# Attention with post-norm and an fp8 feed-forward: the attention output normalised with features on the partitions and moved by DMA to the projection, six stack loads a group

### What is the reference?

```python
qkv = sn_dense(batch, W_qkv, u_qkv, sigma_qkv)        # x @ (sigma_param / sigma * W)
q, k, v = (split_heads(t) for t in jnp.split(qkv, 3, axis=-1))
att = jnp.einsum('bhqd,bhkd->bhqk', q, k) * scale
att = jnp.where(causal == 0, big_neg, att)
x_a = jnp.einsum('bhqk,bhkd->bhqd', jax.nn.softmax(att, axis=-1), v)
x_a = sn_dense(x_a.transpose(0, 2, 1, 3).reshape(b, n, d), W_proj, u_proj, sigma_proj)
x = _layernorm(x + x_a)
x_q = jnp.clip(x / input_scale, -448, 448).astype(float8_e4m3fn).astype(x.dtype) * input_scale
out = _layernorm(x + (jnp.einsum('bsi,oi->bso', x_q, weight_fp8 * weight_scale) + bias))
```

### What does the change do?

The output of a group and half stays with features on the partitions. The sums (4 partitions of 512) are spread by DMA to 128 partitions of 16, DVE takes the reciprocals, one DMA stores them in DRAM and another loads them back broadcast over each head's 32 partitions, POOL multiplies a_out_t by them in place, and four DMAs (one a head) move the rows to the tile that the projection reads, now double buffered by sequence. The events of this path are laid after fixed steps of the group's 12, by the table NORMALISE (step: kind, group offset, half). Both sets of transposes, the ACT copy, and the store and load of the output are gone. The q and k columns of the weights are reordered so that a partition's four heads lie together in DRAM; the stacks are loaded by 6 DMAs a group instead of 12, and the shift rows by 3 instead of 4. The slots of projection and finish are 42 instead of 46 in a full sequence and stand in another order; the last chain of a sequence is carried into the next one.

```diff
                     for part in range(2):
                         nc.vector.tensor_scalar(
-                            W["qk"][:, c, :, part * GD:(part + 1) * GD],
-                            qkv_raw[:, c, part * D:(part + 1) * D].rearrange("p (g d) -> p g d", g=NG),
+                            W["qk"][:, c, :, part * GD:(part + 1) * GD].rearrange("p g (d h) -> p g d h", h=HG),
+                            qkv_raw[:, c, part * D:(part + 1) * D].rearrange("p (g h d) -> p g d h", g=NG, h=HG),
...
 
 
+NORMALISE = {9: [("sum_move", 0, 1)], 0: [("inverse", -1, 1)],
+             1: [("sum_move", -1, 0), ("inv_store", -1, 1)], 2: [("inv_load", -1, 1)],
+             3: [("inverse", -1, 0)], 4: [("normalise", -1, 1), ("inv_store", -1, 0)], 6: [("o_move", -1, 1), ("inv_load", -1, 0)],
+             8: [("normalise", -1, 0)], 10: [("o_move", -1, 0)]}
 def diagonal(s):
     c, kt = STEPS[s]
     return kt >= HT * c
@@ -313,9 +319,7 @@
     out = [Event("max", 1, i, 0, MAXIMA[i][2] * (MAXIMA[i][4] + 100) / 960, M_BANK) for i in range(len(MAXIMA))]
     out[0].first = out[MAXIMA_LATE].first = True
     out.insert(MAXIMA_LATE + 6, Event("shift", 1, 1, 0, 0.3, M_BANK))
-    out.insert(MAXIMA_LATE + 3, Event("out", 0, 1, 0, 0.9, M_BANK))
     out.insert(14, Event("shift", 0, 0, 0, 0.3, M_BANK))
-    out.insert(8, Event("out", -1, 0, 0, 0.9, M_BANK))
...
@@ -371,9 +368,9 @@
                     for c in range(2):
                         if behind == LAST[c]:
                             out.append(Event("evacuate", u + du, c))
-                            evacuated_at[u + du, c] = len(out)
                 steps_spent += 4 * cols / 2400 + 0.2
         out.append(Event("gap", u, 1))
+        out += [Event(kind, u + du, c) for kind, du, c in NORMALISE.get(s, ()) if not (first and du < 0)]
         steps_spent += BETWEEN
     steps_spent = steps_cost + 1
...
@@ -404,10 +401,10 @@
         pe = Event("p_qk", ahead, i, h, 0.95, fills)
         slots.append([pe, Event("p_hi", ahead, i, h, needs=pe), Event("p_left", ahead, i, h, needs=pe),
                       Event("p_mid", ahead, i, h, needs=pe), Event("p_lo", ahead, i, h)])
-    slots[-1].append(Event("p_store_qk", ahead, 0, h))
     for t in range(HT):
         pe = Event("p_v", ahead, t, h, 0.95, fills)
         slots.append([pe, Event("p_v_copy", ahead, t, h, needs=pe)])
+    slots[-3].append(Event("p_store_qk", ahead, 0, h))
     slots[-1].append(Event("p_store_v", ahead, 0, h, needs=pe))
     slots[-1].append(Event("p_load", ahead + 1, 0, h, needs=pe))
...
     front, back = [], []
-    for c in range(KC):
-        pe = Event("f_ot", ahead, c, h, 0.55, fills)
-        front.append([pe, ev("f_ot_copy", c, pe)])
-    ot_last = pe
-    front[-1].append(ev("f_load_o", 0, pe))
     adds = []
     for t in range(HT):
-        pe = Event("f_pj", ahead, t, h, 0.95, fills, needs=ot_last)
+        pe = Event("f_pj", ahead, t, h, 0.95, fills)
         front.append([pe, ev("f_add1", t, pe)])
         adds.append(pe)
...
     middle = [
         [ev("f_stats1", HT - 1, adds[-1])],
-        [ev("f_aggr1"), ev("f_norm1")],
-        [],
+        [ev("f_aggr1")],
+        [ev("f_norm1")],
         [ev("f_x1", 0), ev("f_x1", 1)],
...
-def full_script(p_ahead, f_ahead, fills):
+def full_script(p_ahead, f_ahead, fills, carried):
 
 
     p0, p1 = (project_items(p_ahead, h, fills) for h in range(2))
     front0, middle0, back0, after0 = finish_items(f_ahead, 0, fills)
     front1, middle1, back1, after1 = finish_items(f_ahead, 1, fills)
-    slots = front0 + p0[:8] + front1[:2] + back0 + front1[2:] + p0[8:] + p1[:8] + back1 + p1[8:]
-    mid0_at, mid1_at = len(front0), len(front0) + 8 + 2 + len(back0) + 4
-    after0_at = len(front0) + 8 + 2 + len(back0)
-    after1_at = mid1_at + 12 + len(back1)
-    beside(slots, (middle0, mid0_at), (after0, after0_at), (middle1, mid1_at), (after1, after1_at))
-    slots[len(slots) - 7].append(Event("f_load", f_ahead + 1, 0, 0, needs=front1[-1][0]))
-    return slots
+    slots = front0 + p0 + back0 + front1 + p1 + back1
+    mid0_at, after0_at = len(front0), len(front0 + p0 + back0)
+    mid1_at = after0_at + len(front1)
+    beside(slots, (carried, 0), (middle0, mid0_at), (after0, after0_at), (middle1, mid1_at))
+    slots[-3].append(Event("f_load", f_ahead + 1, 0, 0, needs=front1[-1][0]))
+    return slots, after1
+def one_batch_back(chain):
+    return [[replace(e, u=e.u - 1) for e in events] for events in chain]
...
 def load_stacks(eng, S, T, b, g):
 
     buf = (NG * b + g) % STACKS
-    for r in range(len(Q_PARTS)):
-        rows = slice(r * HD, (r + 1) * HD)
-        for stack, part, first in ((T["k_stack"], K_PARTS[r], GD), (T["q_stack"], Q_PARTS[r], 0)):
-            src = S["qk"][bass.ds(b, 1), g, part, first:first + GD, :]
-            eng.dma_start(stack[buf][rows, :, :], src.rearrange("a (h d) n -> (a d) h n", h=HG)
-                          ).then_inc(T["stack_loaded"][buf], 16)
+    q_stack, k_stack, loaded = T["q_stack"][buf], T["k_stack"][buf], T["stack_loaded"][buf]
+    row = 0
+    for part in range(3):
+        parts = 3 - part
+        rows = slice(row, row + parts * HD)
+        k_rows = S["qk"][b, g, 0:parts, GD:P, :].rearrange("t (d h) n -> t d (h n)", h=HG)
+        eng.dma_start(k_stack[rows, :, :], k_rows).then_inc(loaded, 16)
+        q_rows = S["qk"][b, g, part, 0:GD, :].rearrange("(d h) n -> d (h n)", h=HG)
+        eng.dma_start(q_stack[rows, :, :], q_rows.unsqueeze(0).to_broadcast([parts, HD, HG * N])
+                      ).then_inc(loaded, 16)
...
                         sp.wait_ge(free[job.bank], job.after)
+                        stack = q_stack[(NG * it + u) % STACKS]
+                        for part in range(3):
+                            sp.dma_start(stack[ROWS + part:ROWS + part + 1, :, x * HALF:(x + 1) * HALF],
+                                         shift_t[x][part:3 * HG:3, :]).then_inc(shift_loaded[x], 16)
+                    group = NG * it + u
+                    if e.kind == "sum_move":
+                        sp.wait_ge(evacuated, 2 * group + 1 - x + 1)
+                        wait_past(sp, inv_ready, 2 * group - x)
+                        sp.dma_start(sums[x][:], out_t[x][HD:P:2 * HD, :]).then_inc(sums_moved[x], 16)
+                    if e.kind == "inv_store":
+                        sp.wait_ge(inv_ready, 2 * group + 1 - x + 1)
+                        sp.dma_start(S["inv"][group, x].rearrange("(p f) -> p f", p=P), inv_sum[x][:]
+                                     ).then_inc(inv_stored[x], 16)
+                    if e.kind == "inv_load":
+                        sp.wait_ge(inv_stored[x], 16 * (group + 1))
+                        wait_past(sp, normalised, 2 * group - x)
+                        rows = S["inv"][group, x].rearrange("(h n) -> h n", h=HG).unsqueeze(1)
+                        sp.dma_start(inv_wide[x][:], rows.to_broadcast([HG, 2 * HD, HALF])).then_inc(inv_loaded[x], 16)
+                    if e.kind == "o_move":
+                        sp.wait_ge(normalised, 2 * group + 1 - x + 1)
+                        to_batch, g = group // NG, group % NG
+                        if to_batch >= 2:
+                            sp.wait_ge(x1_ready, HT * 2 * (to_batch - 1) + HT)
                         for head in range(HG):
-                            sp.dma_start(q_stack[(NG * it + u) % STACKS][ROWS:STACK, head, x * HALF:(x + 1) * HALF],
-                                         shift_t[x][3 * head:3 * head + 3, :]).then_inc(shift_loaded[x], 16)
-                    if e.kind == "out":
-                        sp.wait_ge(free[job.bank], job.after)
-                        g = u % NG
-                        dst = S["out"][bass.ds(it + u // NG, 1), x, :, :, g * GD:(g + 1) * GD]
-                        sp.dma_start(dst.rearrange("a p t n -> (a p) t n"),
-                                     out_n[x][:].rearrange("p t h d -> p t (h d)")).then_inc(out_stored[x], 16)
+                            row = g % 2 * GD + head * HD
+                            sp.dma_start(f_o_t[to_batch % 2][row:row + HD, g // 2, x * HALF:(x + 1) * HALF],
+                                         out_t[x][32 * head:32 * head + HD, :]).then_inc(o_moved[x], 16)
...
-                    if e.kind == "out":
-                        pe.wait_ge(evacuated, 2 * group + 1 - x + 1)
-                        for t in range(HT):
-                            last = nc.tensor.transpose(into[:, t * P:(t + 1) * P], out_t[x][:, t * P:(t + 1) * P],
-                                                       W["ident"][:])
-                        last.then_inc(full, 1)
...
                                                     start=c == 0, stop=c == KC - 1)
                         last.then_inc(full, 1)
-                    if e.kind == "f_ot":
+                    if e.kind == "f_pj":
+                        b, at = it + u, (1 - h) * HALF + x * P
                         if x == 0:
```

(113 more changed lines are left out.)

### What did one profiled run look like?

The page is one execution under the profiler, slowest core; times in us unless marked ns, Lnnn a source line. Parts: engine busy times, 40 slices in busy tenths (PEclk is TensorE's granted clock), DMA queues, the critical chain, the costliest instruction groups (busy, mean ns, idle before and its releaser), DMA issues.

```text
span 2608.1 us, 51150 instructions
## 1 busy us (share of the span) xinstructions
PE 2454.3 (94%) x16660; PEld 1207.0 (46%) x16660; DVE 2041.9 (78%) x6823; ACT 1855.4 (71%) x4292; POOL 983.9 (38%) x1810
## 2 busy tenths in 40 slices
PE   4499999999999999999999999999999999999994
PEld 3244444444444445444444444444444444443333
DVE  2477788788888888888888888888888888888753
ACT  3177777777777777777777777777777777777672
POOL 1122244443334434334443433444343344424243
PEclk8899999999999999999999999999999999999996
DMA  2656545645664664566466456546646654655301
GB/s 87 132 108 107 119 90 118 131 81 126 112 123 92 121 131 78 128 114 121 92 123 131 76 129 114 117 92 127 129 74 133 108 122 92 120 99 74 77 16 61
DMA packets 258137, 275.33 MB, mean 106 GB/s; under 512 B 87248, under 2 KB 187856, under 8 KB 257872
## 3 DMA queue, kind: packets, MB, share of 16 engines
q1 hardware_dynamic: 257872, 272.06, 53.4%
HBM read 169.74 MB, written 100.66 MB: 104 GB/s over the span
## 4 chain that ended last, share of the span: by engine, by line
PE 66%; DVE 14%; ACT 7%; POOL 5%; issue 3%; DMA 2%; SPq 0%; ACTq 0%; DVEq 0%; POOLq 0%
PE a_pv L848 16%; PE a_s L829 16%; PE a_bank L861 13%; PE a_bank L886 6%; DVE a_masked L1025 5%; PE a_bank L906 4%; PE a_bank L891 4%; ACT a_probs L946 3%; PE a_bank L924 3%; DVE p_left L1063 2%; DVE a_row_part L1030 2%; POOL f_xq L1189 2%; PE a_bank L877 2%; POOL f_scaled L1185 2%; PE a_bank L870 1%
## 5 line engine op out<-in xcount | busy, mean ns | idle before, releaser
L946 ACT ACTIVATE a_probs<-a_s 128x512 f32<-128x512 f32 (+3 forms) x3072 | 1404.7, 494 | 446.1 <-PE a_s L829 422.8
L1025 DVE CUSTOM_DVE_ANT_0 a_masked<-a_bank,w_causal 128x128 f32<-128x128 f32 (+3 forms) x2048 | 901.4, 485 | 159.5 <-PE a_bank L861 156.9
L829 PE MATMUL a_s<-a_q,a_k 99*128 99x512 bf16 (+3 forms) x3072 | 992.9, 331 | 21.7 <-ACT a_probs L946 19.1
L861 PE MATMUL a_bank<-a_k,a_q 96*128 96x512 bf16 (+3 forms) x3072 | 790.1, 327 | 33.8 <-DMA a_q<-scratch_qk 22.6
L1030 DVE TENSOR_REDUCE a_row_part<-a_bank 128x1 f32<-128x512 f32 x1024 | 667.8, 683 | 131.3 <-PE a_bank L861 127.0
L1133 POOL TENSOR_SCALAR_AFFINE_SELECT a_probs<-a_probs 128x512 f32<-128x512 f32 x512 | 325.1, 635 | 898.1 <-ACT a_probs L946 898.1
L848 PE MATMUL a_pv<-a_probs,a_v 128*32 128x512 f32 (+3 forms) x6144 | 656.7, 499 | 5.2 <-POOL a_probs L1133 5.2
L829 PEld LDWEIGHTS a_s<-a_q,a_k 99*128 99x128 bf16 x3072 | 289.5, 97 | 645.6 <-ACT a_probs L946 476.3
L861 PEld LDWEIGHTS a_bank<-a_k,a_q 96*128 96x128 bf16 x3072 | 289.4, 98 | 228.2 <-issue 25.2
L886 PE MATMUL a_bank<-p_xt,w_qk 128*128 128x256 f32 x1024 | 274.7, 393 | 30.9 <-DVE p_left L1063 20.0
L1161 POOL TENSOR_TENSOR p_parts<-p_left,p_parts 128x256 bf16<-128x256 f32 x256 | 174.5, 683 | 307.7 <-ACT p_parts L963 307.6
(11 more groups left out here) (92 smaller groups left out, 1877.6 us busy)
## 6 DMA issues: line engine op xcount, KB each, us to landing
scratch_qk<-p_parts SPq DMA_DIRECT2D x96, 512.0 KB, 5.9
a_k<-scratch_qk SPq DMA_DIRECT2D x384, 128.0 KB, 6.7
a_q<-scratch_qk SPq DMA_DIRECT2D x384, 128.0 KB, 7.2
p_xt<-batch_transposed SPq DMA_DIRECT2D x32, 512.0 KB, 5.1
scratch_v<-p_v SPq DMA_DIRECT2D x32, 512.0 KB, 3.4
a_vin<-scratch_v SPq DMA_DIRECT2D x64, 256.0 KB, 9.6
scratch_out<-a_out_n SPq DMA_DIRECT2D x128, 128.0 KB, 2.6
f_x<-L_attn_batch SPq DMA_DIRECT2D x32, 512.0 KB, 4.1
```

Source lines behind the costliest of these rows:

```text
L829: nc.tensor.matmul(s_ps[(HG * s + h) % S_BANKS][:, 0:cols], k_stack[buf][0:STACK, h, kt * P:(kt + 1) * P], q_stack[buf][0:STACK, h, first: ...
L861: last = nc.tensor.matmul(into[:, i * n:(i + 1) * n], q_stack[buf][0:ROWS, h0 + i, qt * P:(qt + 1) * P], k_stack[buf][0:ROWS, h0 + i, k0:k ...
L946: nc.scalar.activation(probs[s % PROBS][:, h, 0:cols], s_ps[(HG * s + h) % S_BANKS][:, 0:cols], ACT.Exp, scale=SCALE).then_inc(exp_done, 1)
L1025: last = nc.vector.tensor_tensor_reduce(out=masked[job.bank][:, i * cols:(i + 1) * cols], in0=from_bank[:, i * cols:(i + 1) * cols], in1=W ...
```

### How fast was the old version?

| | before |
|---|---|
| time, median of 3 (us) | 2618.22 (2613.65 to 2622.58) |
| profiled execution, its own time (us) | 2609.78 |
| span of the profile (us) | 2608.1 |
| granted TensorE clock, mean | 0.978 |
| TensorE busy | 2454.3 us, 94%, 16660 matmuls |
| VectorE (DVE) busy | 2041.9 us, 78%, 6823 instructions |
| ScalarE (ACT) busy | 1855.4 us, 71%, 4292 instructions |
| GpSimd (POOL) busy | 983.9 us, 38%, 1810 instructions |
| DMA | 275.33 MB, 258137 packets, 106 GB/s |

### What did the forecast say?

The prediction took TensorE to set the pace, with 66% of the chain and busy for 94% of the span. It summed 2618 - 89 + 18 = 2547 us, less a few us to 2543, range 2490 to 2625.

### What happened to the run time?

The kernel now needs 33.7% more time.

The changed kernel takes 3503.07 us (median of 4, 3481.71 to 3517.02) against 2619.78 us of the kernel before beside it: a ratio of 1.337, interval 1.329 to 1.345. It is a third slower, far outside the range of the prediction.

What follows compares the result with a forecast made beforehand.

Steps and rivals of the forecast that it cites:

- The stack loads "may give a few us back": Larger runs of bytes in the stack loads, with wider spacing of finish chains, lower the forecast from 2547 to 2543 us.
- Hops, and the longer tail, 10 us: Five DMA hops' waits ahead of shift moves and stack loads in SyncE's queue, plus a longer final tail, cost 10 us.
- The gain, 89 us: Transposes off TensorE, multiply off DVE and copy off ACT, weighted by chain shares: 78 + 8 + 3 = 89 us saved.
- POOL's multiplies, 8 us: 128 added multiplies, 163 us of POOL's busy time, cost 8 us at POOL's 5% of the chain.
- The way to end slower, about 2750 us, with 0.13 for any slower end: A multiply's broadcast load behind stack loads holds select, then TensorE, about 2 us per half, 256 us; slower chance 0.13.

### Why was the prediction wrong?

The main cause: the six new stack loads copy 3, 2 or 1 parts each with the part as the outermost dimension, so that most of their bytes go over a few of the 16 DMA engines. While they run and the core stands, the DMA is 0.15 busy, the time of 2.4 engines, with three packets under way in nearly all of a stretch of 9 us, and the last load of a group lands after 23.3 us instead of 9.6. The DMA of the sums is issued right behind them; DVE, which takes the reciprocals of the sums, waits for it 866.4 us in total, 13.8 us in each of 63 waits, about one in each of the 64 groups, and TensorE waits 760.1 us for DVE. With the same bytes in twelve loads that have 16 rows outermost, and nothing else changed, the kernel took 2723 us instead of 3503: 780 of the 883 us lost. With only the narrow loads put into the kernel before, it took 3226 us instead of 2615.

Point by point:

- **The stack loads "may give a few us back".** This is the step that failed, and it had no row behind it. Larger runs of bytes were counted as a small gain, and the loads' own time was put at nothing; that the outermost dimension had gone from 16 to 3 or 2 in four of the six was not read from the diff. The term is 780 us of loss in the changed kernel, and 611 us in the kernel before. Larger rows by themselves are worth nothing here: the kernel before, with its twelve loads given 16 rows of 8 KB instead of 64 pieces of 2 KB, took 2617.55 us, ratio 1.0004 (0.9993 to 1.0016).
- **Hops, and the longer tail, 10 us.** The hops are the DMAs that carry the sums and their inverses from one place to the next. Far too small: even with the twelve wide loads it is 167 us (2723.03 us with the whole path, 2555.91 with POOL's multiplies alone; the 31.6 us of reciprocals on DVE are in the difference too). The prediction gave the hops a group of 12 steps, saw them ahead of the stack loads in the queue, and did not follow which of them stand behind. The lower half's sums are issued just behind the loads of a group: in one such place of the trace with wide loads 7.4 us pass while the loads are issued and 8.4 us until the sums land, and DVE waits 153.1 us for sums over the run. That this place is what costs the 167 us was not shown: with the loads issued after step 2 or step 6 of the group instead of at its begin the wait for the sums fell to 12.0 us, but the kernel took 3156 and 3267 us, while TensorE waited 436.0 and 423.5 us for the shift rows behind them (the row maxima, which DMAs of 4 KB move into the stack that the scores are computed from). What the hops cost without loads in front of them stays open.
- **The gain, 89 us.** The terms as rounded give 89, unrounded 88. Right in kind, too large by a third: with transposes, copy and multiply gone, wide loads and no normalising path (the division by the sums is left out) the kernel took 2550.11 us, 67 us less than before. TensorE's busy time fell by 71.1 us there, not by the 117.8 us that the groups of transposes had. The work taken off DVE and ACT is in the 67 us too, with the reciprocals, which the change keeps; the moves of the output rows and the new order of the slots were not taken apart from it.
- **POOL's multiplies, 8 us.** Right as far as it was measured: put back alone, with nothing to wait for by DMA, their 163.9 us of busy time cost 5.8 us, which the runs, 8 to 9 us apart among themselves, do not tell from nothing.
- **The way to end slower, about 2750 us, with 0.13 for any slower end.** The mechanism was near: a short DMA of the path stands behind the stack loads. But it was put at about 2 us in each of 128 halves, for the inverses ahead of POOL; it was the sums ahead of DVE, once a group, at 13.8 us. POOL waits 244.2 us for the inverses, but TensorE waits only 6.1 us for POOL's selects.

TensorE's mean granted clock fell from 0.978 to 0.862, and the rows show it to go with the stalls: in a stall from 1552 to 1568 us of its span it is 1.00 (2.4 GHz) in the 5 us in which TensorE stops, 0.52 in the next 5 us and 0.50 (1.2 GHz) in the two after that, in the last of which TensorE works again. With wide loads the clock is 0.959, and the same 15892 matmuls keep TensorE busy for 2436.0 us instead of 2529.5: 93.5 of the 780 us are this, the others idle time.

### What carries over to other kernels?

When a DMA is rewritten to copy more at once, look at what its outermost dimension has become, on both sides; a leading dimension of copies or parts can leave most DMA engines without work (0.15 busy here), and in the profile this reads as a core that stands while the DMA share is low too. A hand-off by DMA cost here what stood in front of it in its queue: 25.6 us for 8 KB behind the six loads and 8.4 us behind the twelve, where a move of the output rows, 32 KB, lands after 2.0 us. So list, for each short DMA, the large ones issued before it, and who waits. Moving the large ones elsewhere only helps if nothing short stands behind them there.

### What did the runs show of the hardware?

The narrow loads (the six of the change) were slow but spent little DMA engine time; the wide ones are the twelve of 16 rows of 8 KB that carry the same bytes. The queue's share times the span is 0.281 x 3495.6 = 982 us of all 16 engines in the changed kernel and 0.534 x 2722.2 = 1454 us with wide loads, for the same 291 MB. From 1555 to 1560 us of the changed kernel, in a stall, the DMA moved 60 GB/s at a share of 0.15, 2.4 engines: 25 GB/s for one. In the kernel with wide loads a stretch of 5 us with the loads under way shows 134 GB/s at a share of 1.09, 8 GB/s for each of 16 (the share adds up the packets that start in the stretch, so it can pass 1). The columns are the stretch and its length, the busy time of TensorE, its weight loads, DVE, ACT and POOL, then the granted clock, the DMA share and GB/s:
```profile
1520.00:1525.00 5.00, 5.00 (x29) 2.65 (x28) 4.87 (x23) 3.70 (x7) 1.34 (x3) 1.00 1.09 134
```
So going from 2.4 to 16 engines brought the landing of the v load, last of a group's loads, from 23.3 to 9.9 us, 2.3 times and not 6 times sooner. The packets say where the rest went: one of 8 KB took 309 ns (median over the run) with narrow loads and 1029 ns with wide ones, 3.3 times as long. What makes them slower together stays open: each of these loads writes only 16 partitions, and no run here varies that.
